# Graph attention on 8 cores: five words of head 1 made during the late projections and kept in DRAM

**Profiler page.** The page is one execution under the profiler, slowest core; times in us unless marked ns, Lnnn a source line. Parts: engine busy times, 40 slices in busy tenths (PEclk is TensorE's granted clock), DMA queues, the critical chain, the costliest instruction groups (busy, mean ns, idle before and its releaser), DMA issues.

```text
span 391.2 us, 13543 instructions; the slowest of 8 cores (387.6 to 391.2 us)
## 1 busy us (share of the span) xinstructions
PE 363.1 (93%) x5942; PEld 281.2 (72%) x5942; DVE 352.5 (90%) x479; ACT 326.2 (83%) x447; POOL 319.2 (82%) x262
## 2 busy tenths in 40 slices
PE   8997999989999999998999979999899899999990
PEld 3354555435555565557999979989889799899890
DVE  0778998989978873999999999999999999999995
ACT  1667565198898898979999989999999999999932
POOL 1278696058879876798899999999999999999971
PEclk9999999999999999999999989999999999999995
DMA  7988799759996636024000000010010010000004
GB/s 171 310 220 244 218 247 255 280 156 312 234 316 205 194 112 216 26 83 150 3 25 20 3 38 8 4 42 4 2 44 2 3 42 4 3 2 3 5 3 162
DMA packets 19227, 42.75 MB, mean 109 GB/s; under 512 B 2224, under 2 KB 2272, under 8 KB 19168
## 3 DMA queue, kind: packets, MB, share of 16 engines
q1 hardware_dynamic: 19168, 41.88, 36.0%
HBM read 39.23 MB, written 2.65 MB: 107 GB/s over the span
## 4 chain that ended last, share of the span: by engine, by line
DVE 43%; PE 33%; POOL 14%; issue 3%; ACT 3%; DMA 2%; DVEq 0%; ACTq 0%; POOLq 0%
DVE word L743 32%; PE acc L439 22%; POOL word L939 12%; PE acc L507 3%; DMA x_in<-x_t_dram 2%; DVE x_max L686 2%; PE acc L509 2%; DVE place L691 2%; PE s_ps L387 1%; PE s_ps L399 1%; ACT word L568 1%; ACT word L574 1%; DVE y L721 1%; DVE moments L884 1%; PE s_ps L421 1%
## 5 line engine op out<-in xcount | busy, mean ns | idle before, releaser
L743 DVE SCALAR_TENSOR_TENSOR word<-s_ps,r_word,mask 128x768 f32<-128x768 f32 x258 | 241.3, 1008 | 0.0
L939 POOL TENSOR_TENSOR word<-word,mask 128x768 f32<-128x768 f32 x126 | 194.2, 1575 | 13.6 <-ACT word L574 12.8
L507 PE MATMUL acc<-place,word 128*128 128x130 f16 x2016 | 184.6, 221 | 10.4 <-POOL word L939 8.0
L507 PEld LDWEIGHTS acc<-place,word 128*128 128x128 bf16 x2016 | 177.3, 98 | 16.7 <-POOL word L939 10.1
L509 PE MATMUL acc<-place,word 128*128 128x65 f16 x2016 | 182.8, 193 | 0.0
L509 PEld LDWEIGHTS acc<-place,word 128*128 128x128 f16 x2016 | 176.9, 98 | 3.0
L439 PE MATMUL acc<-w_parts,place 128*128 128x512 f16 x576 | 131.9, 379 | 1.4 <-DVE y L721 1.2
L568 ACT ACTIVATE word<-s_sb,neg_r_word 128x768 f32<-128x768 f32 x126 | 116.8, 931 | 1.6 <-PE acc L509 1.6
L574 ACT ACTIVATE word<-word,r_word 128x768 f32<-128x768 f32 x126 | 116.7, 932 | 0.5
L439 PEld LDWEIGHTS acc<-w_parts,place 128*128 128x128 f16 x576 | 52.9, 98 | 59.9 <-issue 1.9
L949 POOL TENSOR_TENSOR place<-y,place 128x512 f16<-128x512 f32 x48 | 56.8, 1204 | 22.2 <-ACT place L602 22.1
(11 more groups left out here) (99 smaller groups left out, 238.5 us busy)
## 6 DMA issues: line engine op xcount, KB each, us to landing
raw<-adj_t_dram SPq DMA_DIRECT2D x48, 384.0 KB, 5.6
x_in<-x_t_dram SPq DMA_DIRECT2D x48, 256.0 KB, 5.2
s_sb<-s_rows_dram SPq DMA_DIRECT2D x7, 384.0 KB, 3.8
res<-x_dram SPq DMA_DIRECT2D x6, 256.0 KB, 4.5
out_dram<-res SPq DMA_DIRECT2D x6, 256.0 KB, 2.7
place<-w_n_dram SPq DMA_DIRECT2D x4, 256.0 KB, 5.5
place<-w_t_dram SPq DMA_DIRECT2D x4, 256.0 KB, 7.9
x_biased_dram<-res SPq DMA_DIRECT2D x4, 256.0 KB, 2.0
```

What stands on the lines that cost most here:

```text
L507: nc.tensor.matmul(out, hi[:, i * P:(i + 1) * P], v, start=m == 0 and place == 0, stop=False, skip_group_check=True)
L743: nc.vector.scalar_tensor_tensor(out=word[:, slot_of(n), :], in0=s_ps[h % 2][:, 0:ROWS], scalar=r_word[:, k, h:h + 1], in1=mask[:, k, :], ...
L939: nc.gpsimd.tensor_tensor(tile, tile, mask[:, tile_at(h, m), :], ALU.mult).then_inc(pool_words, 1)
```

**Timings so far.**

| | us |
|---|---|
| median of 2 runs | 392.49 (392.14 to 392.84) |
| the profiled execution, its own time | 393.09 |
| its span on core 1, the slowest (cores: 387.6 to 391.2) | 391.2 |
| busy: PE / DVE / ACT / POOL | 363.1 / 352.5 / 326.2 / 319.2 |

**Reference program.**

```python
h = (x @ W.T + b).reshape(N, H, DH).transpose(1, 0, 2)            # N 6144, H 8, DH 64
a = jnp.einsum('hnd,hdk->hnk', h, aw)
scores = jax.nn.leaky_relu(a[:, :, 0][:, :, None] + a[:, :, 1][:, None, :], 0.2)
mask = (adj > 0)[None, :, :]
p = jax.nn.softmax(jnp.where(mask, scores, NEG), axis=2)
p = jnp.where(mask, p, 0.0)
out = jnp.einsum('hij,hjd->hid', p, h).transpose(1, 0, 2).reshape(N, H * DH)
x = _layernorm(x + out, axis=-1)
```

**Change tried.** In steps 11, 13, 16, 18 and 20 of the late projections VectorE makes the words of tiles 27, 29, 31, 33 and 35 of head 1 into two slots set aside; ScalarE's queue stores them to DRAM, and SyncE's queue loads them into their ring slots in head 1. Up to word 41 eight ring slots turn instead of ten. The spread of head 1's scores moves from step 23 to step 9. The other 43 words of head 1 are divided into 14 for GpSimd and ScalarE and 29 for VectorE (16 and 32 of 48 before). The own rows 2 to 5 load behind the last adjacency tile, the closing steps of head 1 come two tiles later, and the bias scores stand behind the score weights, with 13 warming matmuls ahead and 3 behind instead of 8, 3 and 4.

```diff
+STAGED = 2
+BANKED = (27,29,31,33,35)
+BANKED_AT = (11,13,16,18,20)
+BANKED_HEAD = 1
+BESIDE_BANKED = (2,5,8,11,14,17,20,23,26,30,34,38,41,45)
-POOL_TILES = (TEN, SIXTEEN, SEVENTEEN, SIXTEEN, SEVENTEEN, SIXTEEN, SEVENTEEN, SEVENTEEN)
-DVE_TILES = tuple(tuple(k for k in range(TILES) if k not in tiles) for tiles in POOL_TILES)
+POOL_TILES = (TEN, BESIDE_BANKED, SEVENTEEN, SIXTEEN, SEVENTEEN, SIXTEEN, SEVENTEEN, SEVENTEEN)
+DVE_TILES = tuple(tuple(k for k in range(TILES) if k not in tiles and not (h == BANKED_HEAD and k in BANKED))
+                  for h, tiles in enumerate(POOL_TILES))
-SPREAD_FIRST_AT = 23
+SPREAD_FIRST_AT = 9
-FEW = RING - RAW
+FEW = RING - RAW - STAGED
-OWN_AFTER = (28, 30, 43, 45, 47, 47)
+OWN_AFTER = (28,30,47,47,47,47)
-WARMING = 8
-WARMING_ON, KEPT_WARM = 3, 4
+WARMING = 13
+KEPT_WARM = 3
-TAKE_AT = (None, 20, 18) + (16,) * (HEADS - 3)
+TAKE_AT = (None, 20, 20, 18) + (16,) * (HEADS - 4)
...
-    return FEW + n - RAW_FREE_AT if n < RAW_FREE_AT + RAW else slot_of(n - RING)
+    return FEW + n - RAW_FREE_AT if n < RAW_FREE_AT + RING - FEW else slot_of(n - RING)
...
-    return 0 if n < RAW_FREE_AT + RAW else n - RING + 1
+    return 0 if n < RAW_FREE_AT + RING - FEW else n - RING + 1
...
+    def wait_slot(engine, h, m):
+        n = h * TILES + m
+        if freed_by(n):
+            engine.wait_ge(tiles_done, freed_by(n))
+        if RAW_FREE_AT <= n < RAW_FREE_AT + STAGED:
+            k = n - RAW_FREE_AT
+            engine.wait_ge(bank_stored[k], 16 * len(BANKED[k::STAGED]))
+        elif h == 0 and slot_of(n) >= FEW:
+            engine.wait_ge(masks_made, masks_before(False, TILES))
+            engine.wait_ge(masks_compared, masks_before(True, TILES))
...
+            def load_banked(e):
+                n = BANKED_HEAD * TILES + BANKED[e]
+                sp.wait_ge(bank_stored[e % STAGED], 16 * (e // STAGED + 1))
+                sp.wait_ge(tiles_done, freed_by(n))
+                sp.dma_start(word[:, slot_of(n), :], t["banked"][e]).then_inc(bank_loaded[e], 16)
...
-            for h in range(2, HEADS):
+            load_words(2)
+            for e in range(len(BANKED)):
+                load_banked(e)
+            for h in range(3, HEADS):
                 load_words(h)
...
+            def store_banked(e):
+                act.wait_ge(bank_made, e + 1)
+                act.dma_start(t["banked"][e], word[:, FEW + e % STAGED, :]).then_inc(bank_stored[e % STAGED], 16)
...
+                for e in range(len(BANKED)):
+                    if BANKED_AT[e] + 1 == j:
+                        store_banked(e)
...
+            def bank_word(e):
+                k = BANKED[e]
+                if e == 0:
+                    dve.wait_ge(s_spread, 2)
+                if e >= STAGED:
+                    dve.wait_ge(bank_stored[e % STAGED], 16 * (e // STAGED))
+                wait_mask(dve, PLACE_OF[k])
+                nc.vector.scalar_tensor_tensor(
+                    out=word[:, FEW + e % STAGED, :], in0=s_ps[BANKED_HEAD][:, 0:ROWS], scalar=r_word[:, k, BANKED_HEAD:BANKED_HEAD + 1],
+                    in1=mask[:, k, :], op0=ALU.max, op1=ALU.mult).then_inc(bank_made, 1)
...
+                for e in range(len(BANKED)):
+                    if BANKED_AT[e] == j:
+                        bank_word(e)
```

More of the change, by code:

```diff
@@ L74 @@
 NEXT_SPREAD_AT = 8
-WARMING = 8
-WARMING_ON, KEPT_WARM = 3, 4
+WARMING = 13
+KEPT_WARM = 3
 X_FIRST = 1
 TOPS_AHEAD_FROM = 20
-TAKE_AT = (None, 20, 18) + (16,) * (HEADS - 3)
-ADD_AT = (None, 22, 20) + (18,) * (HEADS - 3)
-INVERT_AT = (None, 30, 27) + (22,) * (HEADS - 3)
-OUT_AT = (None, 33, 31) + (27,) * (HEADS - 3)
+TAKE_AT = (None, 20, 20, 18) + (16,) * (HEADS - 4)
+ADD_AT = (None, 22, 22, 20) + (18,) * (HEADS - 4)
+INVERT_AT = (None, 30, 30, 27) + (22,) * (HEADS - 4)
+OUT_AT = (None, 33, 33, 31) + (27,) * (HEADS - 4)
 NORMED_BY_ACT, NORMED_BY_POOL = (0, 2), (1, 5)
@@ L167, in freed_by, with banked @@
         return max(0, n - FEW + 1)
-    return 0 if n < RAW_FREE_AT + RAW else n - RING + 1
+    return 0 if n < RAW_FREE_AT + RING - FEW else n - RING + 1
+def banked(h, m):
+    return h == BANKED_HEAD and m in BANKED
 def slot_count(i, slots):
@@ L217, in attend_block @@
         r_arg, r_expo, r_lead = (fsb(n, [P, TILES * HEADS]) for n in ("r_arg", "r_expo", "r_lead"))
-        fsb("between", [P, FEW * ROWS - XS * KB * P - TILES * SC - 3 * TILES * HEADS])
+        fsb("between", [P, (FEW + STAGED) * ROWS - XS * KB * P - TILES * SC - 3 * TILES * HEADS])
         raw = fsb("raw", [P, RAW, ROWS], i32)
@@ L289, in attend_block @@
     scaled, leads_split, rests_split = sem("scaled"), sem("leads_split"), sem("rests_split")
+    bank_made, bank_stored = sem("bank_made"), [sem(f"bank_stored{k}") for k in range(STAGED)]
+    bank_loaded = [sem(f"bank_loaded{k}") for k in range(len(BANKED))]
     dve_words, excess_set, maxed, pool_words = sem("dve_words"), sem("excess_set"), sem("maxed"), sem("pool_words")
@@ L387, in keep_busy, with make_score_weights @@
                     nc.tensor.matmul(s_ps[0][:, 0:4 * P], warm[:, 0:P], warm[:, :], start=True, stop=True)
-            def make_bias_scores():
+            def make_score_weights():
                 pe.wait_ge(small_loaded, 16)
[L391 to L395, removed]
                 for b in range(FB):
@@ L400, in make_score_weights @@
                 last.then_inc(wa_summed, 1)
+                for b in range(FB):
+                    nc.tensor.matmul(ps_wa[:, KB, :], b_col[:, b:b + 1].broadcast_to([P, P]), aw_sb[:, b, :],
+                                     start=b == 0, stop=b == FB - 1)
                 keep_busy(KEPT_WARM)
@@ L457, in _ @@
             keep_busy(WARMING)
-            make_bias_scores()
-            keep_busy(WARMING_ON)
             make_score_weights()
@@ L482, in wait_word @@
                     pe.wait_ge(dens_split, dens_for(m))
-                if m in POOL_TILES[h]:
+                if banked(h, m):
+                    pe.wait_ge(bank_loaded[BANKED.index(m)], 16)
+                elif m in POOL_TILES[h]:
                     pe.wait_ge(pool_words, words_before(POOL_TILES, h, m) + 1)
@@ L562, in excess @@
                 n = h * TILES + m
[L563 to L567, removed]
+                wait_slot(act, h, m)
                 nc.scalar.activation(word[:, slot_of(n), :], s_sb[:, h % 2, :], ACT.Relu,
@@ L735, in make_word @@
                 k = tile_at(h, m)
-                if freed_by(n):
-                    dve.wait_ge(tiles_done, freed_by(n))
+                wait_slot(dve, h, m)
                 if h == 0:
                     wait_mask(dve, m)
-                    if slot_of(n) >= FEW:
-                        dve.wait_ge(masks_made, masks_before(False, TILES))
-                        dve.wait_ge(masks_compared, masks_before(True, TILES))
                 nc.vector.scalar_tensor_tensor(
@@ L1012, in build @@
     t["x_biased"] = nc.dram_tensor("x_biased_dram", (ROWS - OWN_SLOTS * P, F_OUT), mybir.dt.float32, kind="Internal").ap()
+    t["banked"] = nc.dram_tensor("banked_dram", (len(BANKED), P, ROWS), mybir.dt.float32, kind="Internal").ap()
     with ExitStack() as ctx:
```

**After the run.** Change in run time: -0.49%.

The changed kernel takes 391.32 us (median), the kernel before beside it 392.84 us; the ratio is 0.9951, 95% interval 0.9935 to 0.9967. That is 1.9 us (1.3 to 2.6 by the interval), within the forecast range; the forecast of 2.7 us lies just outside the interval. (Ratios leave out executions in which one die ran slower, so they, not the medians, are compared here.)

What follows compares the result with a forecast made beforehand. The prediction took the three makers of words (VectorE, ScalarE, GpSimd), not TensorE, to be the limit from 190 us. Its sum was 392.5 - 3.0 saved + 0.3 for a late y = 389.8 us, range 387.3 to 392.4 us.

Steps and rivals of the forecast that it cites:

- The stage from head 1 on is bound by the word makers, and the new division saves VectorE 3.0 us: From 190 us VectorE, ScalarE and GpSimd, not TensorE, are the limit; three words fewer in head 1 save VectorE 3.0 us.
- TensorE's 8.7 us of idle time between 200 and 370 us can take in 3 us: From 200 to 370 us TensorE's 8.7 us of idle time was said to take in the 3 us saved.
- The three sides shrink alike, ScalarE by 3.7 us: In head 1 VectorE saves 3.0, GpSimd 3.1 and ScalarE 3.7 us, so none of the three keeps the old end.
- A charge of 0.3 us for late steps that become too full: In steps 11 to 20, two added words fall where VectorE has only 1.2 us free; 0.3 us for a late y.
- strongest way to the other side: In the late steps, y comes late and TensorE passes on four to six delays of about 1 us: 394 us, within 2%.
- The reordered warming, the bias scores and the later own rows are worth nothing: At the front and in loading, the later own rows and the reordered warming were taken as nothing.
- The shorter ring of eight slots up to word 41: Before word 41, two slots fewer cost VectorE only time it has to spare, 6.2 us idle in 146 to 157 us.

Runs made afterwards that it cites:

- three kernels with head 1 made as before: The kernel before; it with only reordered warming, bias scores and later own rows; it with TensorE's matmuls halved for five head 1 tiles: 208.85, 208.35, 208.60 us y to end.
- three with head 1's saving: The changed kernel; it with the old warming and bias-score order; it with head 1's five words neither made, stored nor loaded: 206.95, 206.75, 206.80 us y to end.
- the two unblocked: Five words left out of head 4 instead of head 1 (ratio 0.9879); the changed kernel with half of TensorE's matmuls left out for tiles 1 to 5 of head 1 (0.9933).

**Why the prediction held in its range and missed in its sum.**

The main cause of the outcome: five words of head 1 no longer have to be made in head 1, where VectorE, ScalarE and GpSimd limit the kernel, and VectorE makes them instead in late projection steps in which it had time to spare. That takes 3.0 us of work off VectorE, 3.1 off GpSimd and 3.7 off ScalarE. Of it 1.9 us reached the end (ratio 0.9951, 0.9935 to 0.9967), because TensorE cannot follow at the start of head 1. The traces below are compared by their last part, from VectorE's last scaling of values (the end of the late steps) to its last normalising, as medians of eight cores of one execution; it took 208.85 us before and 206.95 us after.

- *The stage from head 1 on is bound by the word makers, and the new division saves VectorE 3.0 us.* Right, as a saving. With five words of head 4 left out and head 1 made as before, the last part fell from 208.85 to 205.40 us; with the change and half of TensorE's matmuls left out for five tiles of head 1, to 205.70 us. Both come to the 3.0 us of words, within the 0.5 us by which kernels with head 1 made as before scatter (208.35 to 208.85 us).
- *TensorE's 8.7 us of idle time between 200 and 370 us can take in 3 us.* This is the step that failed. The idle time was counted in the wrong place. The saving falls into head 1, and there TensorE had 0.63 us free in the 20 us from 180 on (core 0), and only 0.6 us in the prediction's own first stretch, 190 to 210 us; after the change it has none, its weight loads run for 19.99 of the 20 us, and VectorE and ScalarE stand still for 0.90 and 0.98 us, mostly because the slot of their next word has not been read. The idle time that TensorE has 30 us later, 5.7 us between 220 and 280 us on core 0, cannot be used by words that find no slot at 190 us: the ring holds 17. Leaving the same matmuls out of both kernels, about 1.3 us of TensorE's work, shows it: the changed kernel's last part became 1.25 us shorter and the kernel before's 0.25 us (0.8 and 0.1 us on the quickest core of each). Five words left out of head 1 altogether, with nothing stored or loaded, gave only 206.80 us, the changed kernel 206.95 us, and the same number left out of head 4 gave 205.40 us. By the medians, about 1.8 us of 3.0 us are gained in head 1 and 1.2 us lost to slots (means: three kernels with head 1 made as before 208.6, three with head 1's saving 206.8, the two unblocked 205.55 us). By the quickest cores (208.1 to 208.2, 206.1 to 206.4, 205.3 to 205.6 us) the gain is the same 1.8 us and the loss 0.8 us or a little more, so the size of the loss is less sure than its cause.
- *The three sides shrink alike, ScalarE by 3.7 us.* Right in the count of words only: of it ScalarE gives 1.4 us back between 171 and 200 us on core 0, where it waits 2.0 us for slots instead of 0.6, and GpSimd, behind it, waits 3.3 us for ScalarE instead of 2.7.
- *A charge of 0.3 us for late steps that become too full.* Not seen. From the last score to the last y took 108.65 us in the kernel before, in the changed one and with the five words of head 1 left out. VectorE's spare time held all five words (the fifth came at 138 us, behind the stretch to 136 us in which the prediction placed them), and a transfer share of 0.94 on core 0 from 105 to 137 us, instead of the 0.87 without the words, delayed nothing. The forecast's strongest way to the other side, delays of a microsecond at several steps, did not occur either.
- *The reordered warming, the bias scores and the later own rows are worth nothing.* Held, as far as was measured: alone they gave 0.9983 (0.9958 to 1.0007), and making the five words ahead with the old warming order still gave 0.9964 (0.9935 to 0.9993). That the changed kernel reached its last score 0.55 us earlier (66.00 instead of 66.55 us) looked like a gain; with the old order it came at 66.10 us too, so it cannot be told from scatter. The shorter ring of eight slots up to word 41 cost nothing that shows: with it, and with the saving in head 4 instead, the late steps took 108.70 us and VectorE waited for no slot in head 1. The earlier spread of head 1's scores and the later closing steps were not tried apart.

The sum was 3.0 - 0.3 = 2.7 us; what the medians of the traces give is 3.0 - 0.0 - 1.2 = 1.8 us, beside 1.9 us timed. A charge too many and a charge that was missing went in opposite directions, and that they partly cancel is luck. The range, 387.3 to 392.4 us, would have held any gain from 0.1 to 5.2 us, so that the time lies in it says little for the sum.

The Trainium skill, in "Perfetto Trace Analysis", section "Identifying the Most-Contended Engine", says to judge TensorE's headroom by the busy share of its weight loads and the work it does rather than by matmul busy time. In the stretch that turned, 180 to 200 us on core 0, the two measures say the same: weight loads went from 19.21 to 19.99 us of 20, matmul busy time from 19.37 to 20.00. The Trainium skill, on the same page, section "Optimization Strategy", says that where the most-contended engine changes over time, interleaving these regimes may improve performance. Making five words of head 1 in the late steps is such an interleaving, and here 1.9 us came of it.

**What to carry to other kernels.**

Before adding up what a limiting engine saves, look at the stretch in which the saving falls, and ask how much the consumer has free there and how far ahead the ring lets the producer run; free time later on does not count. Work moved out of a bound stage is worth most where the consumer has free time, here a later head (left out of head 4, five words were worth 1.4 us more than left out of head 1); whether it can be carried that far was not tried. To tell a producer's limit from a consumer's, relieve the consumer in both versions: only where it is the limit does the end move.

**What was not expected of the hardware.**

Putting the words' stores (2.0 MB) beside loads that were at work already left the late steps at 108.65 us; the DMA share on core 0 from 105 to 137 us is 0.75 in the kernel before and 0.94 in the changed one. A store of 384 KB took 5.4 us to land. The loads back (2.0 MB) were issued at 185 to 189 us on core 0, in a stretch whose DMA share rose from 0.04 to 0.44, and took 5.9 us each; nothing waited for them.

A lower clock of TensorE shows on the makers of words. Core 7 of the changed kernel, stretches of 15 us (busy PE, PEld, DVE, ACT, POOL, then granted clock):

```profile
255.00:270.00 15.00, 15.00 (x303) 14.99 (x300) 15.00 (x17) 13.79 (x17) 14.55 (x10) 0.89 0.10 29
270.00:285.00 15.00, 14.03 (x318) 13.74 (x315) 14.00 (x17) 15.00 (x20) 14.65 (x13) 1.00 0.01 3
```

and core 0:

```profile
255.00:270.00 15.00, 15.00 (x339) 14.99 (x337) 15.00 (x17) 15.00 (x20) 14.90 (x12) 1.00 0.13 30
270.00:285.00 15.00, 13.21 (x295) 12.77 (x293) 15.00 (x18) 15.00 (x19) 14.84 (x12) 1.00 0.07 17
```

A mean granted clock of 0.89 is time at the 2.4 GHz level with some at 1.2 GHz. In that stretch core 7 got through 303 recorded matmuls instead of 339. ScalarE waited 1.2 us for TensorE in it, and in the next VectorE waited 1.0 us, not for a slot but for `den`, which by the code GpSimd works out from the sums of a finished head; core 0 had neither wait. This is not special to the change: in the kernel before, core 1 had a mean clock of 0.94 from 210 to 240 us, and ScalarE waited 1.0 us for TensorE there.
